# The last chunk of a DLRM tower: one group of transposes earlier, one result later, one bias matmul moved

### What is the reference?

```python
# 2048 samples, 27 features: row ids[:, f] of table f, 128 floats
e = jnp.stack([tbl_f[ids[:, f]] for f in range(27)], axis=1)       # 2048 x 27 x 128
inter = jnp.einsum('bfd,bgd->bfg', e, e)[:, TRIU_I, TRIU_J]        # 351 pair products
h = jnp.concatenate([e.reshape(2048, -1), inter, dense_ctx], axis=1)
h = jnp.maximum(h @ W_top1 + b_top1, 0.0)                          # 3823 -> 512
h = jnp.maximum(h @ W_top2 + b_top2, 0.0)                          # 512 -> 256
y = h @ W_top3                                                     # 256 -> 1
```

### Which lines change?

In the last chunk's step, the last x group (group 6, features 24 to 26) is transposed by PE directly behind chunk 14's pair matmuls, ahead of fc1 of feature 16 and of the transposes of chunk 14's hidden layer; ACT and DVE split it ahead of their part of that layer. One fc1 feature fewer stands before the grams and one more behind them, and those between the quads stand at other places. DVE's result of chunk 14 leaves the gram adds of chunk 15 and stands behind the split of the last pairs. The bank `misc`, which that result still uses, is replaced by the first gram bank (`spare`) for the last pairs and hidden layer. The matmul that puts b2 into fc2's bank moves from between the last pair transposes to ahead of the wait for relu.

```diff
-LAST_FILL = {2: 19, 4: 20, 5: 21, 6: 22}
+LAST_FILL = {2: 18, 3: 19, 5: 20, 6: 21}
+        spare = gram[0][:, 0:2, :, :].rearrange("p i u b -> p (i u) b")
             def last_pairs(m, par, c):
                 pe.wait_ge(pack_first, 1)
-                pe.wait_ge(y_done, c)
                 nc.tensor.transpose(xt[:, 0, :], packed[:, 0:P], ident[:, :]).then_inc(pair_first, 1)
-                pe.wait_ge(h1_done, c)
-                nc.tensor.matmul(acc[1 - par][:, 0:H2], ident[:, :], b2[:, :], start=True, stop=False)
...
-                    tr = nc.tensor.transpose(misc_turn[:, k, :], packed[:, k * P:(k + 1) * P], ident[:, :])
+                    tr = nc.tensor.transpose(spare[:, k, :], packed[:, k * P:(k + 1) * P], ident[:, :])
...
+                pe.wait_ge(h1_done, c)
+                nc.tensor.matmul(bank, ident[:, :], b2[:, :], start=True, stop=False)
                 pe.wait_ge(relu_first, 1)
...
                 fc1_pairs(m, 0, c - 1)
+                turn_group(m, 1, 6, buffer=LAST_BUFFER)
                 fc1(m, 1, [16])
                 turn_h1(c - 1)
-                turn_group(m, 1, 6, buffer=LAST_BUFFER)
-                fc1(m, 1, [17, 18])
+                fc1(m, 1, [17])
                 pe.wait_ge(x_low, NC * NG)
                 for q in range(QUADS):
                     grams(m, 1, q, last_gram)
...
-                fc1(m, 1, [23, 24, 25])
+                fc1(m, 1, [22, 23, 24, 25])
...
# ScalarE, last chunk
                 relu1(0, c - 1)
+                high(m, 1, 6)
                 h1_copy(c - 1)
-                high(m, 1, 6)
...
# VectorE
             def pack(c, last=False):
                 dve.wait_ge(gram_read, (c + 1) * QUADS)
-                if not (isinstance(c, int) and c == 0):
+                if last:
+                    dve.wait_ge(h1_turned, c)
+                elif not (isinstance(c, int) and c == 0):
                     dve.wait_ge(h2_done, c)
                     dve.wait_ge(y_done, c)
...
+                low(m, 1, 6)
                 h1_low(c - 1)
-                low(m, 1, 6)
                 for q in range(QUADS):
                     add_low(c, q, last_gram)
-                    if q == 1:
-                        result(c - 1)
                 pack(c, last=True)
                 last_pairs_low(c)
+                result(c - 1)
                 last_h1_low(c)
```

More of the change, by code:

```diff
@@ L378, in last_fc2 @@
                 for k in range(half, 2 * half):
-                    tr = nc.tensor.transpose(misc_turn[:, k, :], h1[:, k * P:(k + 1) * P], ident[:, :])
+                    tr = nc.tensor.transpose(spare[:, k, :], h1[:, k * P:(k + 1) * P], ident[:, :])
                 tr.then_inc(h1_turned, 1)
@@ L553, in last_pairs_high @@
                 nc.scalar.copy(th[:, rest, :].rearrange("p k (t j) -> p k t j", j=Q),
-                               misc_turn[:, rest, :].rearrange("p k (j t) -> p k t j", j=Q)).then_inc(pair_high, 1)
+                               spare[:, rest, :].rearrange("p k (j t) -> p k t j", j=Q)).then_inc(pair_high, 1)
             def last_h1(par, c):
@@ L564, in last_h1 @@
                 act.wait_ge(h1_turned, c + 1)
-                nc.scalar.copy(th[:, half:2 * half, :], misc_turn[:, half:2 * half, :]).then_inc(h1t_high, 1)
+                nc.scalar.copy(th[:, half:2 * half, :], spare[:, half:2 * half, :]).then_inc(h1t_high, 1)
             def chunk(m, par, first=False, last=False):
@@ L698, in last_pairs_low @@
             def last_pairs_low(c):
-                for part, bank in ((slice(0, 1), xt), (slice(1, KT), misc_turn)):
+                for part, bank in ((slice(0, 1), xt), (slice(1, KT), spare)):
                     if part.start == 0:
@@ L711, in last_h1_low @@
                 half = H1 // P // 2
-                for part, bank in ((slice(0, half), xt), (slice(half, 2 * half), misc_turn)):
+                for part, bank in ((slice(0, half), xt), (slice(half, 2 * half), spare)):
                     if part.start == 0:
```

### What did one profiled run look like?

One profiled execution on the slowest core, in us unless ns is written; L12 is line 12 of the kernel. 1 busy time (PEld: TensorE's weight loads), 2 busy tenths in 40 slices (PEclk: granted clock), 3 DMA queues, 4 the chain that ended last, 5 costly groups with the idle time before them and its releaser, 6 DMA issues.

```text
span 564.7 us, 12503 instructions
## 1 busy us (share of the span) xinstructions
PE 519.3 (92%) x2691; PEld 484.6 (86%) x2691; DVE 303.9 (54%) x801; ACT 263.5 (47%) x763; POOL 401.5 (71%) x429
## 2 busy tenths in 40 slices
PE   1878999899999989999998999989999999999996
PEld 0767989799998989989898999979899898988894
DVE  4875546455453644546364554636555364655673
ACT  5885535344443534445343444425344453535461
POOL 6776777777777777777777777777777777777600
PEclk9998999999999999999999999999999999999998
DMA  6883222222222222222222222122121222222200
GB/s 186 266 262 98 54 54 56 57 55 54 59 54 54 58 54 54 55 56 53 56 55 53 53 57 55 52 59 53 52 57 54 54 53 59 53 54 57 52 2 1
DMA packets 27026, 37.84 MB, mean 67 GB/s; under 512 B 14551, under 2 KB 16359, under 8 KB 26983
## 3 DMA queue, kind: packets, MB, share of 16 engines
q0 software_dynamic: 13600, 27.88, 18.7%
q1 hardware_dynamic: 8295, 9.19, 5.4%
q10 hardware_dynamic: 5088, 0.33, 0.6%
HBM read 37.35 MB, written 0.01 MB: 66 GB/s over the span
## 4 chain that ended last, share of the span: by engine, by line
PE 58%; DMA 16%; issue 14%; POOL 7%; ACT 3%; DVE 1%; POOLq 1%; ACTq 0%; DVEq 0%; SPq 0%
DMA rows<-in_tbl_dram,idx 12%; PE gram L294 7%; PE acc L279 7%; POOL rows L238 7%; PE acc_x_turned L279 6%; PE acc_x_turned L264 6%; PE acc L280 6%; PE acc L281 6%; PE acc_x_turned L280 5%; PE acc_x_turned L281 5%; DMA arena<-in_w_dram 3%; PE misc L324 1%; ACT w_high L510 1%; PE acc_x_turned L313 1%; PE acc_x_turned L317 1%
## 5 line engine op out<-in xcount | busy, mean ns | idle before, releaser
L238 POOL DMA_INDIRECT rows<-in_tbl_dram,idx x425 | 401.3, 944 | 133.4 <-issue 110.1
L522 ACT ACTIVATE arena<-gram 32x108 f32<-32x108 f32 x504 | 126.6, 251 | 70.3 <-PE gram L294 60.2
L653 DVE TENSOR_TENSOR arena<-gram,arena 32x108 f32<-32x108 f32 x504 | 133.3, 264 | 28.6 <-ACT arena L522 23.1
L631 DVE TENSOR_TENSOR x_split<-acc_x_turned,x_split 128x512 fp32r<-128x512 f32 (+1 forms) x112 | 75.2, 671 | 126.6 <-ACT x_split L501 124.5
L501 ACT CAST x_split<-acc_x_turned 128x512 fp32r<-128x512 f32 (+1 forms) x112 | 63.9, 570 | 118.8 <-PE acc_x_turned L264 111.9
L264 PE MATMUL acc_x_turned<-ident,rows 128*128 128x128 f32 x425 | 75.5, 281 | 37.2 <-DMA rows<-in_tbl_dram,idx 27.5
L264 PEld LDWEIGHTS acc_x_turned<-ident,rows 128*128 128x128 f32 x425 | 54.7, 141 | 57.5 <-DMA rows<-in_tbl_dram,idx 28.6
L279 PE MATMUL acc_x_turned<-w_high,x_split 128*128 128x512 f32 x216 | 99.4, 460 | 1.6 <-DVE x_split L631 1.6
L279 PE MATMUL acc<-w_high,x_split 128*128 128x512 f32 x216 | 98.5, 456 | 0.9 <-DVE x_split L631 0.9
L280 PE MATMUL acc_x_turned<-w_low,x_split 128*128 128x512 f32 x216 | 87.4, 405 | 0.0
L281 PE MATMUL acc_x_turned<-w_high,x_split 128*128 128x512 f32 x216 | 86.8, 402 | 0.0
(11 more groups left out here) (91 smaller groups left out, 377.7 us busy)
## 6 DMA issues: line engine op xcount, KB each, us to landing
fetched_rows<-in_tbl_dram SPq DMA_DIRECT2D x896, 0.5 KB
arena<-in_w_dram SPq DMA_DIRECT2D x27, 256.0 KB, 3.7
rows<-in_tbl_dram,idx POOLq DMA_INDIRECT x425
packed<-in_dense_ctx_dram ACTq DMA_DIRECT2D x64, 2.0 KB
arena<-in_w_tail_dram SPq DMA_DIRECT2D x2, 256.0 KB, 4.3
arena<-in_W_top_dram SPq DMA_DIRECT2D x2, 256.0 KB, 4.1
arena<-in_w_tail_dram SPq DMA_DIRECT2D x1, 224.0 KB, 4.0
idx<-in_ids_dram ACTq DMA_DIRECT2D x14, 13.5 KB, 1.8
```

Source lines behind the costliest of these rows:

```text
L238: nc.gpsimd.indirect_dma_start(rows[:, slot, :], None, t[f"tbl_{f}"], bass.IndirectOffsetOnAxis(ap=idx[par][:, f:f + 1], axis=0),).then_in ...
L522: nc.scalar.mul(d, banks[q % len(banks)][a:a + FP, :, 0, a:a + NF].rearrange("p t g -> p g t"), 0.5).then_inc(gram_half, 1)
L631: nc.vector.tensor_tensor(xs[par][:, 1, :, a:a + n], xt[:, 0:n, :].rearrange("p f s -> p s f"), xs[par][:, 0, :, a:a + n].bitcast(F32), AL ...
L653: ins = nc.vector.tensor_tensor(d, banks[q % len(banks)][a:a + FP, :, 1, a:a + NF].rearrange("p t g -> p g t"), d, ALU.add)
```

### How long did it take before?

| | |
|---|---|
| median of 3 executions | 563.43 us (563.27 to 564.84) |
| the profiled execution's own time | 566.53 us |
| its span in the trace | 564.7 us |
| PE busy | 519.3 us (92%) |
| DVE busy | 303.9 us (54%) |
| ACT busy | 263.5 us (47%) |
| GpSimd (POOL) busy | 401.5 us (71%) |

### What did the forecast say?

Two chains bound the tail: PE up to the grams, then DVE's adds, with pack and last transposes behind. 0.85 plus 0.75 gave 1.6 us, 561.8 from 563.43; with part of the clock's 1.4 us, 561.2 us, range 560.0 to 562.4.

### Faster or slower?

The kernel needs nearly the same time, 0.46% less.

The changed kernel takes 561.67 us (median of 6 executions, 561.47 to 562.7). The kernel before, executed beside it, takes 564.12 us (median of 6, 563.27 to 566.63). The ratio is 0.9954, with a 95% interval of 0.9939 to 0.9969: faster by about half a per cent. The profiled execution of the changed kernel took 561.73 us and has a span of 559.9 us.

What follows compares the result with a forecast made beforehand.

Steps and rivals of the forecast that it cites:

- The grams start 0.85 us earlier: On PE behind chunk 14's pair matmuls: x group, one fc1 feature, hidden-layer transposes, second feature; grams near 539.2, 0.85 us earlier.
- The adds 0.75 us shorter: DVE's gram adds without chunk 14's result (0.93 us): counted 0.75 us shorter, as DVE comes up against ACT's reads.
- The result and b2's matmul cost nothing at their new places: Result in DVE's long wait under PE's last fc1 matmuls, b2's matmul in relu's pause: both cost nothing there.
- The schedule's sum: Earlier grams (0.85 us) and shorter adds (0.75) in the tail: 1.6 us, to 561.8 from 563.43.
- The clock, about 1.4 us: PE at half clock behind its idle stretch before the last pairs: some 1.4 us, which may vanish, giving 560.4; part taken.
- The base: The time of the kernel before, 563.43 us, from which the prediction subtracted its gains.
- The feared other way: PE's slow stretch moves onto pair matmuls and fc2, last x group waits for its gather: 563.9 us; chance of slower 0.03.

### Why was the prediction right?

The changed kernel took 561.67 us, the kernel before 564.12 us (median of six) beside it. The main cause is that VectorE (DVE) can start to transpose chunk 15's pairs 1.53 us sooner, measured from the end of chunk 14's pair matmuls on TensorE (PE): 12.75 us (535.14 to 547.89) instead of 14.28 (536.86 to 551.14). With the pairs earlier and one fc1 feature more ahead of them, PE's idle stretch before the last pairs shrinks from 2.24 to 1.05 us, and a stretch at half clock that most executions of the old kernel had is gone; it cost 1.5 us where it occurred.

Of the old kernel's executions, some hold that stretch and some do not. In 35 later executions ten took 563.25 to 563.74 us (median 563.42, the lower level) and 25 took 564.61 us or more (the upper level), with an overall median of 564.94 us. The table splits the profiled executions of both kernels and of two variants of the changed one: with the last x group and the fc1 features around the grams put back to their old places, and with chunk 14's result put back among the gram adds.

| stretch, us | before | after | x group and fc1 features put back | result put back |
|---|---|---|---|---|
| end of pair matmuls to first gram | 3.21 | 2.44 | 3.21 | 2.39 |
| first gram to first add | 1.05 | 0.79 | 1.05 | 0.79 |
| first add to transposes of the pairs | 10.02 | 9.52 | 9.37 | 10.01 |
| transposes of the pairs to the end of the span | 13.56 | 12.01 | 12.01 | 11.96 |
| sum | 27.84 | 24.76 | 25.64 | 25.15 |

Each half of the schedule was put back alone: the x group with the fc1 features is worth 0.88 us up to the transposes, the moved result 0.44, together 1.32 of the 1.53 us.

- **The time: 561.2 us forecast, 561.67 measured.** The direction and the range (560.0 to 562.4) held, but two terms of the sum and its base were off, and part of the agreement is luck, as the following points say.
- **The grams start 0.85 us earlier, forecast; 0.77 measured.** The prediction let the x group cover the hidden-layer transposes' wait for relu and moved one fc1 feature behind the grams. Both held: those transposes took 0.44 us instead of 0.64, and a feature takes 0.7 to 0.8 us. The three x transposes took 0.37 us instead of 0.33.
- **0.26 us less between first gram and first add, not forecast.** The prediction took PE to reach the grams without a gap. Before, the grams' weight loads waited 0.35 us for DVE's split of the last x group, which ended at 540.01 us, and the first eight gram matmuls took 1.22 us; now the group is split in time and they take 0.95. With the x group and the fc1 features put back this stretch is again 1.05 us.
- **The adds 0.75 us shorter, forecast; 0.50 measured.** This is the mis-sized term. The result took 0.93 us of DVE, and the prediction let only a small part of that be lost to ScalarE's (ACT's) reads of the grams, which it took to follow without gaps. They do not: ACT waited 0.20 us for the grams in front of each of three quads, since chunk 14's fc2 or an fc1 feature stands ahead of these grams on PE. With the result alone put back, the adds went from 9.52 to 10.01 us. With the x group and the fc1 features put back, ACT waited in front of two quads only and the adds took 9.37, so 0.15 us of the term went into the new places of the fc1 features.
- **The result and b2's matmul cost nothing at their new places, forecast and held.** The result sits at 551.75 us and DVE still waits 2.52 us behind it. b2's matmul sits in relu's pause; from the first pair transpose to relu the changed kernel takes 3.84 us, against 3.94 us of the old one at full clock. Moved alone in the old kernel, it made no difference to the time (ratio 0.9992, interval 0.9979 to 1.0005).
- **The schedule's sum: 1.6 us forecast, 1.53 measured up to the transposes, plus 0.10 behind them.** The executions without the half-clock stretch roughly agree: 563.42 us for the old kernel against 561.67, 1.75 us. The sum came out by luck, because the 0.25 us that the adds fell short and the 0.26 us that was not forecast cancel.
- **The clock, about 1.4 us, of which 0.6 was taken.** The mechanism was right: PE stood idle for 2.24 us and then ran six 128x512 matmuls at 0.43 us instead of 0.23 to 0.24, the 1.2 GHz level instead of 2.4, and the ones at both ends of the stretch partly so. With eight spare matmuls in that idle stretch and nothing else changed, the old kernel ran them at full clock, took 563.44 us (563.15 to 564.05) and lost its upper level, 1.50 us below the 564.94 of the old kernel beside it. The Trainium skill ("TensorE: Matmul & The Clock Gate", section "What's actually happening") says that the gate follows how busy PE has recently been, and that the window in which it is watched runs free of the kernel's start. The first half is what the spare matmuls show, with a granted clock of 1.00 instead of 0.50. The second would explain why ten of 35 executions of one program escape the upper level; no run here shows the window's phase.
- **The base did not hold what was subtracted from it.** The prediction started from 563.43 us, the median of three executions, two of which were at the lower level, and took 0.6 us off for the clock. An execution at that level holds nothing of the half-clock stretch in the tail: with the clock held by the spare matmuls the old kernel took the same 563.44 us. From this base the schedule's 1.6 us alone gives 561.8 us, closer to 561.67 than the 561.2 that was forecast. From 564.94 us the clock would have had to be counted in full. In the six executions of before beside the result, three were at either level, so the measured 2.45 us is the schedule's part in all of them and the clock's in some.
- **The feared other way did not occur.** The prediction's rival had PE's slow stretch move onto the pairs and fc2, and the last x group wait for its gather, 563.9 us. In the changed kernel's profile the granted clock is 1.00 through pairs and fc2, and PE starts the last x group without a wait.

Not settled: the kernel with the x group and the fc1 features put back had seven of twelve executions at 564.0 us or more. Its one profile from there shows a full clock at the pairs and fc2, behind a wait of 1.60 us, and chunk 14's pair matmuls end 1.82 us later than in the changed kernel; the other six have no trace. Also open is how much idle time PE may have in the tail without a drop; the changed kernel waits 1.05 us and its profile shows none.

### What carries over to other kernels?

When work is taken out of a chain that is fed by another engine, count the gain only up to the feeder's own waits: 0.93 us removed from VectorE gave 0.50 us, because ScalarE, which feeds it, waited itself. Where a tail leaves TensorE empty ahead of its last matmuls, read the granted clock behind the gap; closing the gap, by an earlier chain or by spare matmuls into a free bank, can be worth nearly as much as the schedule itself (1.5 us against 1.6 to 1.75 here). And if a kernel has two levels, take enough executions to know their shares before a base is chosen, and subtract from a base only what its level holds.

### What was not expected of the hardware?

A second half-clock stretch exists near the start of the kernel. An 8 stands in the fourth slice of the clock row in four of six profiled executions: of the kernel before, of the changed kernel with the result put back, of the changed kernel with the x group put back, and of the old kernel with the spare matmuls, as here:

```profile
PEclk9998999999999999999999999999999999999999
```

Those of the changed kernel and of the old kernel with b2's matmul alone moved have none there. In before, the clock was at half for some 3 us around this window:

```profile
46.00:48.00 2.00, 2.00 (x6) 1.52 (x6) 1.72 (x3) 0.16 (x1) 1.26 (x2) 0.50 0.75 122
```

What the executions lost there shows on GpSimd (POOL). It issues one gather every 1.25 us with a gap of 0.30 us, from the start to some 30 us before the end. In five of the six profiles it waits longer once, at 47 to 50 us, and it waits for PE's x transposes. The first line is from before, the second, at the same place, from the changed kernel:

```profile
49.62 0.94 POOL L238 DMA_INDIRECT rows<-in_tbl_dram,idx  x1 [2.05 <-PE acc_x_turned L264]
```

```profile
47.99 0.94 POOL L239 DMA_INDIRECT rows<-in_tbl_dram,idx  x1 [0.30 <-issue]
```

| profiled execution | that wait, us | end of chunk 14's pair matmuls, us |
|---|---|---|
| changed kernel | 0.30 | 535.14 |
| b2's matmul alone | 0.48 | 535.36 |
| result put back | 0.82 | 535.75 |
| spare matmuls | 1.05 | 535.85 |
| x group put back | 1.89 | 536.96 |
| before | 2.05 | 536.86 |

In all six the last chunk is later by about what GpSimd lost near 49 us, almost 500 us before. That PE's half clock makes the wait longer is likely but not tested. The stretch alone does not set the loss: with the spare matmuls two executions with a mean clock of 0.997 took 563.47 and 563.48 us, hardly more than the six at 1.000 (up to 563.44 us).

None of the edits touches anything ahead of the last chunk's step, and the kernel before and the one with b2's matmul alone moved, which are the same up to the last pairs, differ by 1.5 us there, so this is not the change's doing. The spans of the profiles of before and after differ by 4.8 us (564.7 and 559.9): 1.53 us up to the transposes, 1.55 behind them, and 1.72 ahead of the end of chunk 14's pair matmuls. Whoever subtracts spans would credit the change with all of it; a common event close to the change is the better zero.
